# One-core graph and transformer kernel: narrower edge columns, fp32r bias products, half a Gram matrix, x ahead of the edge lists

## Time and profile before

| | before |
|---|---|
| time, median of 3 | 1008.3 us |
| profiled execution | 1008.36 us, span 1006.5 us |
| TensorE (PE) busy | 873.1 us, 87% |
| VectorE (DVE) busy | 625.3 us, 62% |
| ScalarE (ACT) busy | 309.9 us, 31% |
| mean granted TensorE clock | 0.942 |
| 0 to 48 us: PE, DVE busy; clock | 32.73, 28.52; 1.00 |
| 81 to 99 us: PE, DVE busy; clock | 13.19, 3.67; 0.70 |
| 99 to 116 us | 14.86, 2.08; 0.71 |
| 116 to 133 us | 9.65, 11.47; 0.70 |
| 133 to 295 us (edge chunks) | 161.39, 114.79; 1.00 |

### The profile page before, as it was taken

One profiled execution on the slowest core, in us unless ns is written; L12 is line 12 of the kernel. 1 busy time (PEld: TensorE's weight loads), 2 busy tenths in 40 slices (PEclk: granted clock), 3 DMA queues, 4 the chain that ended last, 5 costly groups with the idle time before them and its releaser, 6 DMA issues. The chain is left out here.

```text
span 1006.5 us, 11350 instructions
## 1 busy us (share of the span) xinstructions
PE 873.1 (87%) x4028; PEld 579.5 (58%) x4028; DVE 625.3 (62%) x1154; ACT 309.9 (31%) x480; POOL 63.0 (6%) x60
## 2 busy tenths in 40 slices
PE   4988699999999998259917999998889799999888
PEld 2467377777777787123315777754436345445664
DVE  7452447777667586501189332378896788886776
ACT  2241022322223132101122020332321587886140
POOL 3000000000000000221066000000000000000010
PEclk9997799999999999669958999999999899999999
DMA  7322003111003123199632020200000100000002
GB/s 242 128 83 105 1 22 105 43 64 63 12 6 105 43 84 126 52 246 354 245 118 85 1 83 1 84 1 0 3 2 1 44 1 1 1 1 1 6 1 83
DMA packets 39558, 66.58 MB, mean 66 GB/s; under 512 B 4268, under 2 KB 13868, under 8 KB 39503
## 3 DMA queue, kind: packets, MB, share of 16 engines
q1 hardware_dynamic: 35455, 56.22, 16.8%
q0 software_dynamic: 2368, 6.89, 2.1%
q10 hardware_dynamic: 1680, 2.75, 0.8%
HBM read 56.35 MB, written 9.50 MB: 65 GB/s over the span
## 5 line engine op out<-in xcount | busy, mean ns | idle before, releaser
L827 PE MATMUL bank<-xT,slot 128*128 128x512 f32 (+1 forms) x248 | 106.8, 431 | 6.1 <-DVE xT L1523 5.8
L827 PE MATMUL bank<-slot 128*128 128x512 f32 (+1 forms) x212 | 86.6, 408 | 19.6 <-DVE xn L1631 9.5
L828 PE MATMUL bank<-xT,slot 128*128 128x512 f32 (+1 forms) x248 | 97.8, 394 | 0.0
L829 PE MATMUL bank<-xT,slot 128*128 128x512 f32 (+1 forms) x248 | 97.7, 394 | 0.0
L1275 ACT ACTIVATE slot<-bank 128x512 fp32r<-128x512 f32 x60 | 35.0, 597 | 167.8 <-PE bank L1079 71.6
L1958 DVE TENSOR_REDUCE key<-bank 128x2 f32<-128x1024 f32 x64 | 75.3, 1218 | 15.8 <-PE bank L1114 15.8
L829 PE MATMUL bank<-slot 128*128 128x512 f32 (+1 forms) x212 | 83.0, 391 | 0.0
L828 PE MATMUL bank<-slot 128*128 128x512 f32 (+1 forms) x212 | 82.9, 391 | 0.0
L1460 ACT ACTIVATE arena<-bank 128x1024 f32<-128x1024 f32 x64 | 65.6, 1027 | 27.6 <-PE bank L1180 27.5
L933 PE MATMUL bank<-xn 128*128 128x256 bf16 x268 | 72.7, 406 | 0.3 <-DVE rows L1654 0.3
L827 PEld LDWEIGHTS bank<-slot 128*128 128x128 f32 x212 | 41.4, 195 | 33.4 <-issue 15.1
(11 more groups left out here) (287 smaller groups left out, 1646.9 us busy)
## 6 DMA issues: line engine op xcount, KB each, us to landing
arena<-in_ewT SPq DMA_DIRECT2D x16, 1024.0 KB, 8.4
arena<-in_edge_attr SPq DMA_DIRECT2D x16, 512.0 KB, 3.4
wraw<-in_qkvT SPq DMA_DIRECT2D x3, 1024.0 KB, 5.0
expert_rows<-rows SPq DMA_DIRECT2D x1, 2560.0 KB, 13.4
wraw<-in_L_ffn_expert_b POOLq DMA_DIRECT2D x16, 160.0 KB, 6.0
expert_results<-wraw ACTq DMA_DIRECT2D x16, 160.0 KB, 5.9
xn<-in_x SPq DMA_DIRECT2D x4, 512.0 KB, 6.4
wraw<-in_L_mix_w_qkv SPq DMA_DIRECT2D x2, 1024.0 KB, 8.4
```

What stands on the lines that cost most here:

```text
L827: pe.matmul(out, L[1], R[0], start=start, stop=False, **kw)
L828: pe.matmul(out, L[0], R[0], start=False, stop=False, **kw)
L829: return pe.matmul(out, L[0], R[1], start=False, stop=stop, **kw)
```

```diff
@@ -37,7 +37,11 @@
 NCH = EDGES // CHUNK
 EA = 64
 IDS = EDGES // P
-WIN = 32
+HALVES = 2
+KH = EK // HALVES
+WIN = 20
+EARLY, LATE = 12, 5
+SPANS = 3
 CELLS = WIN * T
 NW = N + WIN
 ONE_HOTS = 3
@@ -116,15 +120,18 @@
         add("xT", 0, t, bank=t % 4)
     for m in range(C):
         add("G", m, bank=4 + m)
-    for m in range(C):
+    for i in range(4):
+        add("GT", i // 2, i % 2)
+    for m in reversed(range(C)):
         add("GK", m)
     add("VK")
     for m in range(C):
         add("M", m)
     for m in range(C):
         add("B", m)
+    add("R")
+    add("bb")
     add("U")
-    add("R")
     for i, (name, _) in enumerate(middle_steps()):
         add(*name, bank=i % 6)
         if name == ("V", 1):
...
@@ -391,8 +398,9 @@
         cell16 = part(IDS // 2).bitcast(I16).rearrange("p (c k) -> p c k", k=EK)
         src16 = part(IDS // 2).bitcast(I16).rearrange("p (c k) -> p c k", k=EK)
         itmp = [flat[:, i * IDS:(i + 1) * IDS].bitcast(I32) for i in range(2)]
-        base = agg[:, :, :].rearrange("p t e -> p (t e)")[:, 0:2 * NCH].rearrange("p (c v) -> p v c", v=2)
-        plan = agg[:, :, :].rearrange("p t e -> p (t e)")[0:1, 2 * NCH:3 * NCH + 4].bitcast(I32)
+        meta = agg[:, :, :].rearrange("p t e -> p (t e)")
+        base = meta[:, 0:SPANS * NCH].rearrange("p (c v) -> p v c", v=SPANS)
+        plan = meta[0:1, SPANS * NCH:(SPANS + 1) * NCH + 4].bitcast(I32)
         sums = rows[0:EA + 1, :]
         qsq = xn[:, :, :].rearrange("p (r v a) d -> p r v (a d)", r=2, v=2)
 
@@ -405,7 +413,9 @@
         srci = wraw[:, 1, 0:IDS].bitcast(I32)
         dsti = wraw[:, 1, IDS:2 * IDS].bitcast(I32)
         dstr = wraw[0:NCH, 1, 2 * IDS:2 * IDS + CHUNK].bitcast(I32)
-        ends = wraw[0:NCH, 1, 2 * IDS + CHUNK:2 * IDS + CHUNK + 2]
+        ends = wraw[0:NCH, 1, 2 * IDS + CHUNK:2 * IDS + CHUNK + SPANS]
+        half_ends = wraw[0:NCH, 1, 2 * IDS + CHUNK + 8:2 * IDS + CHUNK + 16]
+        dst_halves = dstr.rearrange("p (h e) -> p h e", h=HALVES)
         cblk = agg[:, :, :].rearrange("p (c a) e -> p c (a e)", c=PAIRS)
         onesblk = kst[:, K_IOTA:K_IOTA + P]
         mxh = key[:, 0:8 * T].bitcast(F32).rearrange("p (c j b t) -> p c j b t", c=2, j=2, b=2)
...
@@ -575,7 +588,7 @@
             if k == "xT":
                 return turned(name[2]), bankcols(name)
             if k == "G":
-                return hl(slot[0], name[1]), at(*name)
+                return hl(slot[0], name[1], slice(name[1] * P, D)), at(*name)[:, name[1] * P:D]
             if k == "GK":
                 return hl(slot[2], name[1]), at(*name)
             if k == "M":
@@ -599,6 +612,21 @@
                 return hl(xT[name[1] % 2], name[1] // 2), at(*name)
             raise KeyError(name)
 
+        def mirrored(part_):
+
+            rows_ = ((3,), (2, 1))[part_]
+            blocks = [(k, m) for k in rows_ for m in range(k)]
+            return [(i * P, k, m) for i, (k, m) in enumerate(blocks)]
+
+        def mirror(eng, v, copy):
+            for part_ in range(2):
+                finished(eng, "GT", part_, v)
+                lo_ = 0
+                for k in ((3,), (2, 1))[part_]:
+                    ins = copy(slot[0][:, v, k, 0:k * P], at("GT", part_, v)[:, lo_:lo_ + k * P])
+                    lo_ += k * P
+                ins.then_inc(evicted[bank_of[("GT", part_, v)]], 1)
+
         groups = middle_steps()
         counted = [name for name, _ in groups].index(("V", 0))
 
@@ -614,21 +642,23 @@
             eng.wait_ge(plan_ready, 1)
             return (eng.value_load(plan[0:1, NCH:NCH + 1], min_val=0, max_val=NCH - 1),
                     eng.value_load(plan[0:1, NCH + 1:NCH + 2], min_val=1, max_val=NCH),
-                    eng.value_load(plan[0:1, NCH + 2:NCH + 3], min_val=2, max_val=N // WIN))
-
-        ev = a["edge_attr_64"].rearrange("(c p k) d -> p c (k d)", p=P, k=EK)
+                    eng.value_load(plan[0:1, NCH + 2:NCH + 3], min_val=1, max_val=N // 16))
+
+        ev = a["edge_attr_64"].rearrange("(n p k) d -> p n (k d)", p=P, k=KH)
+        ev_chunks = ev.rearrange("p (c h) e -> p c h e", h=HALVES)
 
         blk = ctx.enter_context(nc.Block())
 
 
         @blk.sync
         def _(sp):
-            for ap, name in ((dstr, "dst_rows"), (dsti, "dst_chunks"), (srci, "src_chunks")):
-                sp.dma_start(ap, a[name]).then_inc(ids_in, 16)
-            sp.dma_start(kst[:, :], a["consts"]).then_inc(const_in, 16)
             xv = a["x"].rearrange("(t p) d -> p t d", p=P)
             for i in range(4):
                 sp.dma_start(xn[:, 2 * i:2 * i + 2, :], xv[:, 2 * i:2 * i + 2, :]).then_inc(x_in[i], 16)
+                if i == 0:
+                    sp.dma_start(kst[:, :], a["consts"]).then_inc(const_in, 16)
+            for ap, name in ((dstr, "dst_rows"), (dsti, "dst_chunks"), (srci, "src_chunks")):
+                sp.dma_start(ap, a[name]).then_inc(ids_in, 16)
 
             wsrc = {
                 "mWk": a["L0_mix_w_qkv"].rearrange("(c p) n -> p c n", p=P)[:, :, D:2 * D],
...
@@ -880,15 +910,23 @@
                 for m in range(C):
                     if t == 0:
                         open_bank("G", m)
-                    ins = pe.matmul(at("G", m), xn[:, t, chunk(m)], xn[:, t, :], start=t == 0, stop=t == T - 1)
+                    ins = pe.matmul(at("G", m)[:, m * P:D], xn[:, t, chunk(m)], xn[:, t, m * P:D], start=t == 0, stop=t == T - 1)
                     if t == T - 1:
                         close(ins)
 
-            for m in range(C):
-                if m == 0:
-                    pe.wait_ge(w_split, windex["mWk"] + 1)
-                    for k in range(C):
-                        emptied(pe, "G", k)
+            for k in range(C):
+                emptied(pe, "G", k)
+            for part_ in range(2):
+                for v in range(2):
+                    o = open_bank("GT", part_, v)
+                    for to, k, m in mirrored(part_):
+                        ins = pe.transpose(o[:, to:to + P], f32(slot[0][:, v, m, chunk(k)]), ident)
+                    close(ins)
+            pe.wait_ge(w_split, windex["mWk"] + 1)
+            for m in reversed(range(C)):
+                if m == C - 2:
+                    for i in range(4):
+                        emptied(pe, "GT", i // 2, i % 2)
                 product(("GK", m), lambda k: sl(0, k, m * P, m * P + P), lambda k: sl(1, k))
             pe.wait_ge(w_split, windex["mWv"] + 1)
             o = open_bank("VK")
@@ -909,35 +947,29 @@
                 product(("B", m), lambda k: sl(3, k, m * P, m * P + P), lambda k: sl(2, k))
 
 
+            def bias_rows(k, first):
+                at_ = first + k
+                return [bias_hl[:, v, at_:at_ + 1].to_broadcast([P, P]) for v in range(2)]
+
+            pe.wait_ge(w_split, windex["WqT"] + 1)
+            pe.wait_ge(biases_split, 1)
+            product(("R",), lambda k: bias_rows(k, C), lambda k: sl(0, k))
+            close(pe.matmul(open_bank("bb")[:, 0:1], ones, bias_sum, start=True, stop=True))
             pe.wait_ge(w_split, windex["WkT"] + 1)
-            pe.wait_ge(small_in, 80)
-            o = open_bank("U")
-            for m in range(C):
-                for k in range(C):
-                    for v in range(2):
-                        pe.matmul(o[:, m:m + 1], f32(slot[2][:, v, k, chunk(m)]), bqc[:, k:k + 1],
-                                  start=k == 0 and v == 0, stop=k == C - 1 and v == 1)
-            for k in range(C):
-                ins = pe.matmul(o[:, C:C + 1], bkc[:, k:k + 1].to_broadcast([P, P]), bqc[:, k:k + 1],
-                                start=k == 0, stop=k == C - 1)
-            close(ins)
-            o = open_bank("R")
-            for k in range(C):
-                for v in range(2):
-                    ins = pe.matmul(o, bkc[:, k:k + 1].to_broadcast([P, P]), f32(slot[0][:, v, k, :]),
-                                    start=k == 0 and v == 0, stop=k == C - 1 and v == 1)
-            close(ins)
-            def chunk_products(half, r):
+            product(("U",), lambda k: bias_rows(k, 0), lambda k: sl(2, k))
+
+            def chunk_products(half, r, every=False):
 
                 for k in range(EK):
-                    pe.matmul(bank[:, 6 + half, 0:CELLS], src_hot[:, r, :, k], cell_hot[:, r, :, k],
+                    lo_, hi_ = (0, WIN) if every or k == 0 else (0, EARLY) if k < KH else (LATE, WIN)
+                    w = slice(lo_ * T, hi_ * T)
+                    pe.matmul(bank[:, 6 + half, w], src_hot[:, r, :, k], cell_hot[:, r, w, k],
                               start=k == 0, stop=k == EK - 1)
                 for k in range(EK):
                     ins = pe.matmul(bank[0:EA + 1, 6 + half, CELLS:CELLS + WIN], ecopy[:, r, k, :], dst_hot[:, r, k, :],
                                     start=k == 0, stop=k == EK - 1)
                 ins.then_inc(chunk_done, 1)
 
-            pe.wait_ge(ones_ready, 1)
             for b in (6, 7):
```

(130 more changed lines are left out.)

## The result

The changed kernel takes 945.53 us (median of 4 runs, 944.23 to 946.52) against 1008.76 us for the kernel before (4 runs): 63.2 us less, a ratio of 0.9371 with a 95% interval of 0.9355 to 0.9388. The profiled execution took 944.95 us, its span is 943.1 us.

What follows compares the result with a forecast made beforehand. TensorE was taken to bound the kernel where the change acts, or to wait there for VectorE in short gaps. Savings of 32 (bias products), 26 (edge chunks), 6 (start) and 1 us (memsets) sum to 65 us: 944 us, range 932 to 957.

Steps and rivals of the forecast that it cites:

- Bias products: From B's end to Q: fp32r rows for fp32 matmuls, and VectorE's row sums and tables overlapped, save 32 us.
- VectorE's work to be overlapped: Before product A: with the tables' wait behind two further products, 13 us of VectorE's row sums and tables overlap them.
- the clock would hold better: In the bias product stretch: TensorE's clock, which dropped there before, should hold better; no separate size given.
- Edge chunks: Count products of 66 chunks: columns fall from 1,024 to 496, weight loads keep some time; 0.40 us per chunk, 26 us.
- TensorE and not VectorE sets the pace: In the edge chunks: VectorE's work per chunk shrinks too, so TensorE stays the limit; no separate size.
- The start: Gram matrix and evictions, 13.66 to 47.85 us: fewer columns and earlier x, less mWv's delay, save 6 us, mirror transposes paid.
- the memsets: At the start: placing the memsets ahead of VK's end gives about 1 us.
- x in front of the edge lists: At the start: x arrives about 2 us sooner, but mWv waits for the late edge lists, its split preceding the last evictions.
- The strongest way to the other side: Edge chunk loop: several chunks exceed the narrow ranges and are redone, about 6 us each; twelve give 1,015 us; slower 0.02.

## Why the prediction was right in the sum and wrong in one term

The time was forecast as 944 us with a range of 932 to 957, faster with 0.97; it is 945.5. The main cause of the gain is two pieces, nearly equal: the bias products, and the columns of the edge chunks. With the bias products put back alone the changed kernel takes 978.4 us, 32.9 more; with the window and the ranges put back alone it takes 975.6 us, 30.0 more. Together that is 62.9 of the 63.2 us measured, or about 61 us when each run is set against the kernel before of its own session (ratios 0.9687 and 0.9659, against 0.9371). Below, G is the Gram matrix at the start; GK, VK, M, B and A are the products that follow it in this order, with the bias products R and U between B and A, and Q comes behind A; from Q on nearly all of the edge chunks are counted.

- **Bias products, forecast 32 us: right.** The two traces differ by 33.6 us from the start of the product B to the first Q product; putting the old bias products back lengthens that stretch by 31.9 us and the kernel by 32.9. Of this, the fp32r rows are by difference the larger part: with only the wait for VectorE's tables put back in front of product A the kernel loses 7.0 us, which leaves 25.9 us. One reading was off: VectorE's work to be overlapped was put at 13 us, but its row sums and tables held A for 9.5 us; the 13.55 us that VectorE is busy between 99 and 133 us hold the first chunks' one-hot matrices too. The sum of 32 us did not hang on it. That the clock would hold better was right as well: before, the granted clock was 0.50 to 0.79 from 89.4 to 129 us; after, it is 1.00 from 82.7 to 105.1 us. The page "TensorE: Matmul & The Clock Gate" of the Trainium skill, section "What's actually happening", has two states, 1.2 and 2.4 GHz; the trace agrees, with 0.50 and 1.00 of full speed. With the wait put back, A starts after 6.1 us without work and its first 3.7 us run at 0.50.
- **Edge chunks, forecast 26 us: right in its mechanism, a little low.** It came to 28.5 us between the traces and 30.0 us when undone. The term was 0.40 us per chunk, since weight loads were thought to keep some; it measured 0.47 us (0.90 to 0.43 us for the four count products). There is no such floor at these sizes: 1,024, 640 and 496 columns take 0.90, 0.56 and 0.43 us, each 0.87 to 0.88 ns per column. That TensorE and not VectorE sets the pace was right: with VectorE's work left as changed and only the columns brought back from 496 to 640, the kernel takes 6.1 us more.
- **The start, forecast 6 us, and 1 us for the memsets: wrong.** The forecast counted as far as the first product with G, and up to there it was good: 6.8 us (47.85 to 41.07). The step that failed is the silent one behind it, that the products after it would run as before. GK takes 13.2 instead of 11.0 us up to VK: its blocks now come in reverse order, so that VK needs first the one that is evicted last and waits 1.50 us for it, and most of the other 0.7 us goes where GK starts at half rate. Then the granted clock fell to 0.50 in VK: with the wait behind it VK took 10.84 us, where it took 7.35 us in a run with five extra matmuls at the end of G, in which VK kept the full rate. So 4.6 us are left when VK starts and 2.2 when M does. M also ran mostly at half rate, but it had done so before (0.60 from 67.2 to 70.0 us), and 1.7 us are left when B starts. The memsets are part of that: they no longer stand behind VK, and the wait in front of M went from 2.30 to 1.79 us, half of what was forecast; VectorE now waits there, until 64.16 us, for ScalarE's part of VK.
- **x in front of the edge lists: the wait was foreseen, but not that it takes everything.** x's lead of 2.6 us was counted as a gain, less the wait for the weight mWv. With the edge lists first again the transposes that fill G's lower blocks start at 38.61 instead of 38.70 us, so the lead is gone by then. The kernel even takes 940.5 us, 5.0 us less than as changed, but that goes with the clock: its executions had a mean granted clock of 0.944 to 0.954 and the changed kernel's 0.942 to 0.947, and at 0.944 both took 946.1 us. That x in front gains nothing is shown; that it lowers the clock is likely and not shown.
- **The strongest way to the other side**, chunks beyond the narrow ranges that the loop would redo in series, did not come about: the traces have 536 matmul instructions for the edge features after the change as before it, eight for each of 67 chunks; there are 66 chunks, so the loop redid one.

The two errors, 5.3 us too much for the start and its memsets and 4.1 us too little for the other two terms, nearly cancel, which is why the sum is closer than its terms. What stays open is when the clock falls in the start. The first fall, at the transposes that fill G and the first products behind them, follows the empty stretch: the five traces in which TensorE is idle for 3.8 to 4.8 us ahead of these transposes all have it, and the two with 1.3 and 1.7 us (edge lists first, and extra matmuls put into the stretch) don't. For the costlier fall in VK this doesn't hold. With the extra matmuls VK ran at full rate and the kernel took 942.2 us, but so it did, after 4.16 us without work, in the run that only multiplied all 160 columns of every count product; and with the edge lists first, after 1.31 us, VK ran at half rate. The same page of the Trainium skill, in "What's actually happening", says that the point at which the clock changes varies from run to run; the runs agree, as five executions of one kernel (edge lists first) had mean granted clocks of 0.944 to 0.954. No run here shows what decides it.

## To carry to other kernels

Price a stage to its end, through the products behind the one that starts earlier: TensorE reached the first product with the Gram matrix 6.8 us sooner and had 1.7 us of that left three products later. Before a load is moved up, look for what is loaded only when the displaced one has been worked on: here a weight waited for the edge lists, and the weight's split stood in front of the evictions. And single-column fp32 matmuls are dear by their number: 36 of them took 15.4 us at half clock before the change (89.46 to 104.84), where twelve fp32r matmuls of 512 columns now take 2.9 at full clock. No run has the single columns at full clock.

## What the runs showed of the hardware

The strided bf16 columns of this kernel cost twice what its fp32r columns do. The count products read every fourth bf16 element, at 0.88 ns per column (1,024 in 0.90 us); an fp32r matmul of 512 columns takes 0.23 us, 0.45 ns per column. No run changed the stride, so that the stride is the reason isn't shown. The Trainium skill's "TensorE: Matmul & The Clock Gate", section "Back-to-back issue gap", has a formula that gives about 109 ns for 256 columns at full clock, an estimate. Here they take 225 ns (0.90 us for four), and the measurement decides.

Two small VectorE instructions were held up until a long GpSimd memset ended. Timelines of GpSimd and of VectorE after the change:

```profile
1.65 7.06 POOL L804 MEMSET arena<- 128x8352 uint16 x1
```

```profile
5.39 0.69 DVE L1564 BATCH_NORM_STATS2 cols<-xn 128x6 f32<-128x512 f32 x1
6.12 0.18 DVE L1565 BATCH_NORM_AGGREGATE cols<-cols 128x2 f32<-128x6 f32 x1
6.34 2.39 DVE L1570 TENSOR_SCALAR cols<-cols 128x2 f32<-128x2 f32 x1
...
13.15 0.17 DVE L1570 TENSOR_SCALAR cols<-cols 128x2 f32<-128x2 f32 x1
```

The same addition on two columns takes 2.39 us beside the memset and 0.17 us later; it ends at 8.73, the memset at 8.71. Before the change a cast of the edge lists stood there and took 2.54 us, ending at 8.94 with the memset at 8.80; after it, moved behind, it takes 0.29 us. The statistics instructions beside the memset keep their 0.69 us, so not every instruction is held up. The Trainium skill's "SBUF — State Buffer", section "Who interferes with whom", says that casts and tensor_scalar can enter a mode that takes a port pair which VectorE shares with GpSimd, and that who comes second is then blocked for the whole instruction of the other; the trace agrees, by the ends given above. The wait held up the first normalisation of x by at most the 2.2 us that the addition lasted longer, on the path on which x was to gain; no run moved the memset.
